# A softmax division on GpSimd, moved one step later with two buffers of reciprocals

**Profile.** One profiled execution on the slowest core, in us unless ns is written; L12 is line 12 of the kernel. 1 busy time (PEld: TensorE's weight loads), 2 busy tenths in 40 slices (PEclk: granted clock), 3 DMA queues, 4 the chain that ended last, 5 costly groups with the idle time before them and its releaser, 6 DMA issues.

```text
span 454.6 us, 13464 instructions
## 1 busy us (share of the span) xinstructions
PE 408.3 (90%) x4289; PEld 370.5 (81%) x4290; DVE 270.0 (59%) x817; ACT 235.0 (52%) x619; POOL 229.9 (51%) x568
## 2 busy tenths in 40 slices
PE   4799989999999999999977971989999999999992
PEld 3599779989899798998875851989999999999991
DVE  4875666776877868767776488724333434343421
ACT  2368866878768687687655331023333342424340
POOL 4034545666666666676665351424545455555322
PEclk9999989999999999999999895899999999999997
DMA  8965535546555465444232121344655545455520
GB/s 219 331 205 151 178 110 170 144 141 187 161 143 134 142 188 161 144 141 150 84 109 82 49 59 56 92 134 127 168 176 160 191 130 190 149 190 155 184 80 7
DMA packets 35634, 65.61 MB, mean 144 GB/s; under 512 B 5158, under 2 KB 23014, under 8 KB 35578
## 3 DMA queue, kind: packets, MB, share of 16 engines
q1 hardware_dynamic: 32360, 58.92, 43.1%
q0 software_dynamic: 3072, 5.76, 4.4%
q10 hardware_dynamic: 146, 0.22, 0.2%
HBM read 52.58 MB, written 13.03 MB: 144 GB/s over the span
## 4 chain that ended last, share of the span: by engine, by line
PE 72%; DVE 12%; POOL 5%; issue 3%; ACT 2%; DMA 2%; SPq 2%; POOLq 0%; DVEq 0%; ACTq 0%
PE p_ps L793 14%; PE y_ps L555 11%; PE p_ps L602 7%; PE y_ps L775 5%; PE s_ps L775 5%; PE s_ps L635 4%; PE j_ps L695 3%; PE p_ps L608 3%; PE s_ps L781 3%; PE o_ps L682 3%; PE y_ps L781 3%; PE p_ps L666 3%; DVE pr L1114 3%; DVE smx L1109 3%; PE p_ps L756 2%
## 5 line engine op out<-in xcount | busy, mean ns | idle before, releaser
L555 PE MATMUL y_ps<-weff,x_mem 121*128 121x193 f32 x400 | 70.4, 328 | 0.1
L793 PE MATMUL p_ps<-w_sb,qk_all 128*128 x384 | 69.6, 331 | 0.0
L555 PEld LDWEIGHTS y_ps<-weff,x_mem 121*128 121x128 f32 x400 | 65.6, 191 | 0.6 <-issue 0.6
L793 PEld LDWEIGHTS p_ps<-w_sb,qk_all 128*128 128x128 f32 x384 | 61.6, 190 | 2.7 <-issue 0.4
L935 ACT ACTIVATE qk_all<-s_ps,b_sb 128x128 f32<-128x128 f32 x96 | 26.5, 375 | 66.9 <-PE s_ps L781 66.9
L827 ACT ACTIVATE sq<-x_mem 121x1024 f32<-121x1024 f32 x25 | 51.7, 2077 | 0.7 <-DMA x_mem<-xcol 0.7
L935 ACT ACTIVATE qk_all<-y_ps,b_sb 128x128 f32<-128x128 f32 x96 | 26.5, 374 | 46.9 <-PE y_ps L781 46.9
L871 ACT ACTIVATE pr<-pr 128x588 f32<-128x588 f32 x32 | 22.6, 705 | 52.5 <-DVE pr L1114 52.5
L1041 POOL DMA_INDIRECT out<-qk_all,s_at x32 | 32.3, 1008 | 29.2 <-POOL s_at L1038 29.2
L602 PE MATMUL p_ps<-xnT,wqkv_sb 97*128 97x128 f32 (+1 forms) x300 | 40.6, 285 | 6.0 <-ACT xnT L836 6.0
L1030 POOL DMA_INDIRECT qk_all<-token_rows,g_at x32 | 32.0, 999 | 26.0 <-POOL g_at L1027 24.9
(11 more groups left out here) (172 smaller groups left out, 864.9 us busy)
## 6 DMA issues: line engine op xcount, KB each, us to landing
x_mem<-w SPq DMA_DIRECT2D x32, 576.0 KB
x_mem<-xcol SPq DMA_DIRECT2D x25, 512.0 KB, 4.2
token_embed<-emb SPq DMA_DIRECT2D x24, 292.0 KB, 2.3
vb<-token_embed SPq DMA_DIRECT2D x64, 73.5 KB
w_sb<-w SPq DMA_DIRECT2D x24, 192.0 KB, 3.0
w_sb<-wtok SPq DMA_DIRECT2D x8, 336.0 KB, 6.4
token_rows<-row SPq DMA_DIRECT2D x64, 39.0 KB
hin<-token_embed SPq DMA_DIRECT2D x64, 38.3 KB
```

Source lines behind the costliest of these rows:

```text
L555: pe.matmul(y[:, 0:DIM + 1], xt[b.ring][:, c, :], weff[:, c, :], start=(c == 0), stop=(c == CHUNKS - 1))
L793: mm = pe.matmul(out_ps[t.par][:, 0:DIM], hT[t.par][:, f, :], w2_sb[:, bass.ds(e, 1), f, :].rearrange("p e d -> p (e d)"), start=(f == 0), ...
```

**Timings so far.**

| | us |
|---|---|
| median of 3 runs | 459.05 |
| lowest, highest | 456.52, 459.96 |
| profiled execution, its time | 456.53 |
| profiled execution, its span | 454.6 |
| TensorE matmuls busy | 408.3 (90%) |
| VectorE busy | 270.0 (59%) |
| ScalarE busy | 235.0 (52%) |
| GpSimd busy | 229.9 (51%) |

**Task.**

```python
h = _L0_tok_ref(x, L0_tok_ln_gamma, L0_tok_ln_beta, L0_tok_W, L0_tok_b)
h = h + _L0_attn_ref(_layernorm(h, axis=-1), L0_attn_w_attn, L0_attn_b_attn, L0_attn_w_proj, L0_attn_b_proj)
h = h + _L0_ffn_ref(_layernorm(h, axis=-1), L0_ffn_Ws, L0_ffn_bs, L0_ffn_W1, L0_ffn_b1, L0_ffn_W2, L0_ffn_b2)

# in _L0_attn_ref
w = jnp.einsum('bhsd,bhtd->bhst', q, k) / jnp.sqrt(jnp.float32(d_head))
w = jax.nn.softmax(w, axis=-1)
a = jnp.einsum('bhst,bhtd->bhsd', w, v)
# in _L0_ffn_ref
logits = xt @ Ws + bs
```

**Modification.** GpSimd divides pair p-1 in step p, where it divided pair p; the place of the division in the step, after the logits of p-4, stays. The reciprocals get two buffers, and VectorE writes the reciprocals of pair p once pair p-2 is divided.

```diff
-        rden = sb("rden", [128, HEADS])
+        rden = [sb(f"rden{i}", [128, HEADS]) for i in range(2)]
...
             def divide(p):
                 pool.wait_ge(rden_done, p.n + 1)
                 x = pr[p.n % 3][:, :, 0:SEQ]
-                pool.tensor_tensor(x, x, rden[:].unsqueeze(2).to_broadcast([128, HEADS, SEQ]), ALU.mult).then_inc(p_done, 1)
+                pool.tensor_tensor(x, x, rden[p.par][:].unsqueeze(2).to_broadcast([128, HEADS, SEQ]), ALU.mult).then_inc(p_done, 1)
...
                     scale_logits(p)
-                if p := pair(0):
+                if p := pair(-1):
                     divide(p)
...
                 dve.wait_ge(den_done, p.n + 1)
-                at_least(dve, p_done, p.n)
-                dve.reciprocal(rden[:], den[:]).then_inc(rden_done, 1)
+                at_least(dve, p_done, p.n - 1)
+                dve.reciprocal(rden[p.par][:], den[:]).then_inc(rden_done, 1)
```

**Outcome.** Run time went up by 3.2%.

The changed kernel takes 475.0 us (median of 4 runs, 471.55 to 481.51), beside 458.76 us for the kernel before: a ratio of 1.0317, with a 95% interval of 1.0244 to 1.039. The forecast was 467 us with 461.5 to 471. It had the direction; the loss is about twice its 8 us, and the time lies outside the range.

What follows compares the result with a forecast made beforehand. TensorE was taken to set the pace in the attention stretch. Five waits at second pairs (7 us) plus the last pairs (2.5 us), less 1.5 us, gave +8 us: 467 us, range 461.5 to 471.

Steps and rivals of the forecast that it cites:

- the removed waits were worth little: GpSimd's 7.7 us of waits for reciprocals, in four places only, can go; elsewhere it gains nothing, as the reciprocal is already there.
- Where the new wait arises: TensorE's turning of probabilities at second pairs of a block waits for GpSimd's division, held behind logits; five places count.
- a sixth such place: Second pair 29: no token matmuls follow, so the delay should drown in a wait and was not counted.
- The size of a wait: At second pairs TensorE waits 1.65 us; its next wait, 0.23 us, absorbs that much; 5 x 1.4 = 7 us.
- The waits of the last pairs: At the end, turning pair 30 waits 2 us for its division, pair 31 behind one more logits; 2.5 us added.
- the sum: Whole kernel: five waits 7 us, last pairs 2.5 us, less 1.5 us, giving +8 us, 467 us.
- the gain at the start: 1.5 us taken off for the early waits for reciprocals and a shorter TensorE pause near the last block.

**Why the forecast had the direction and half of the size.**

**The main cause.** The division now stands behind the router's logits of a step in which TensorE comes to its consumer before GpSimd is done. Where two pairs follow one block TensorE waits for it, five times, 8.1 us in all. That, and the granted clock of TensorE that drops to half in these steps, is most of the loss: in the profiled executions the last turning moved by 15.3 us, of which 8.4 arose in these five steps and 4.7 behind three of them, at half clock; the last pairs added 3.7, and the start took off 1.4. It is shown by adding the waits: the kernel before with those five waits alone took 475.6 us, like the changed kernel's 475.0. Taking them away shows it less cleanly. With the division put ahead of the logits no turning waits, and the time was 467.7 us; with idle matmuls too, where TensorE would pause, it was 459.35 us beside 460.42 for the kernel before, but some of these fill pauses that the kernel before has as well.

**That the removed waits were worth little: right.** GpSimd's 7.7 us of waits for reciprocals fell to 0.0, which brought about 1 us at the start, and the kernel became slower.

**Where the new wait arises: right.** The forecast said that TensorE would wait at five places, the second of two pairs behind one block, and the trace has five waits there. At a sixth such place it expected a later wait to swallow the delay: TensorE waits 1.44 us, and the turnings shift by 1.5 us and back by 1.1.

**The size of a wait: near.** The forecast put 1.65 us for a wait, less 0.23 that a later wait absorbs: 5 x 1.4 = 7 us. The steps became longer by 1.25 to 1.88 us, 8.4 us together. At three of them the wait was 1.83 us, and nothing was absorbed in their own step: what slack there is, 0.4 us, comes after it, as the run with idle matmuls in the waits shows. The waits of the last pairs were put at 2.5 us, and the turnings shifted there by 3.7, of which part is a stretch of half clock from 279.5 us.

**The step that failed: the sum was made at a fixed clock.** It took every duration from rows at full clock and left out what a pause does to the clock itself. In the changed kernel the clock fell to 1.2 GHz for 6.8, 3.4 and 3.4 us at three of the five waits, and the turnings behind them shifted by another 4.7 us. With idle matmuls in the five waits the clock was full from 100 to 235 us, the steps stayed as long, and from pair 6 to pair 25 the turnings shifted by 5.9 us instead of 11.8. On average over the runs the span times the mean clock rose by 6.5 us, from 440.3 to 446.8, and the rest of the span, put down to the clock, by 7.6, from 17.6 to 25.2; some of the 7.6 is waiting at half clock. Two terms of waiting were short too: 7 us for 8.4 in the five waits, and 2.5 us for up to 3.7 at the end.

**What the gain at the start was worth.** The forecast took off 1.5 us for it. The first turnings came 2.4 us closer together in the changed kernel, but the kernel before happened to have 3.4 us of half clock at 59.6 us. With the later step undone at the five places alone, so that the first pairs are divided as in the changed kernel, there was a like stretch at 60.7 us, and they came 1.1 us closer. So about 1 us is the change's own, by this one comparison.

**What the experiments corrected in my own account.** The half clock does not need that wait. With the five waits undone by dividing two pairs in one step, and the last pairs divided as before, the span times clock went back to 440.2 us, but the time was 472.08 us: by the split the loss is all clock. Second-pair steps were still 0.5 to 1.6 us longer than in the kernel before, and all four stretches of half clock between 100 and 235 us stand in or just behind them. But 5.5 us of the profiled run's loss came before its first turning, with 10.2 us at half clock that lie before any pair is divided. With the division ahead of the logits the steps were up to 0.9 us longer and the time was 467.7 us, most of the loss behind the last blocks. In such a step TensorE does the short matmuls of two pairs between two long rows of token matmuls: 3.97 us in the kernel before, at full clock in its profile. The Trainium skill says in "TensorE: Matmul & The Clock Gate", section "A second HAM failure mode: psum-queue depth-cycling", that brief and frequent pauses between groups of matmuls can make the clock swing. The traces agree: in the run with the five waits and the end undone the pauses of these steps were at most 1.1 us, and the clock averaged 0.94 from 100 to 235 us.

**What stays open.** Why the half clock comes at some of these steps and not at others, and how much of the clock's part between 235 and 290 us belongs to the change, is not shown. Runs of one and the same kernel differ by 7 us (the kernel before, 456.5 to 463.3 us, with a clock's part of 13.2 to 24.0), and the one profiled run of it is among the fastest, so it is not known where its slower runs are at half clock.

**What to carry to other kernels.**

Before work is moved to a later step, look not for the step in which it is slack on the average but for the one in which its consumer comes soonest, here the steps with two pairs for one block, and at what stands ahead of it in its own engine's order. A pause of TensorE is to be priced twice, once as time and once for the clock that may fall with it; where the engine's work is thin, a few idle matmuls in an unavoidable wait can be worth more than they cost. To tell the two prices apart, compare the starts of like instructions in two traces. Span times mean granted clock helps over many runs: within the changed kernel, and with the five waits alone added to the kernel before, its standard deviation was 0.6 and 0.4 us, beside 3.3 us for the time in both. But over 22 runs of the kernel before it was 1.6, beside 2.0, and it counts a wait at half clock as clock.

**What the runs showed of the hardware that was not expected.**

A VectorE instruction on 128x4 integers took 0.22 us by itself and 0.90 us when it began 0.30 us after a GpSimd multiplication of 1.18 us: it ended when that did. The Trainium skill says in "SBUF — State Buffer", section "SBUF: two separate sides", that VectorE and GpSimd share a pair of ports as an exclusive lock, which a VectorE instruction takes in a two-port mode, so that the later one waits for the whole of the earlier instruction; the two durations agree with that, but no run here shows the mode. In the kernel with the division ahead of the logits the scores' subtraction came later for it, and three second-pair steps were longer by 0.7 to 0.9 us.

The granted clock's price did not follow the size of the pauses. From 100 to 235 us the clock was at 0.95 of full speed with waits of up to 1.8 us added to the kernel before, and 0.94 in a kernel without them, with second-pair steps longer by 0.5 to 1.6 us and pauses of at most 1.1. Over the whole span the clock's part rose from 17.6 to 24.3 and 30.2 us; in the second of these, part fell behind the last blocks and part (5 us in its profiled run) before the first division, and it is not settled how much is chance.
